# Hyperbolic attention units taken in pairs, with a square root on ScalarE

**Profile.** The page is one execution under the profiler, slowest core; times in us unless marked ns, Lnnn a source line. Parts: engine busy times, 40 slices in busy tenths (PEclk is TensorE's granted clock), DMA queues, the critical chain, the costliest instruction groups (busy, mean ns, idle before and its releaser), DMA issues. The chain is left out here.

```text
span 3832.9 us, 46793 instructions
## 1 busy us (share of the span) xinstructions
PE 2769.4 (72%) x15484; PEld 1192.8 (31%) x15484; DVE 2408.0 (63%) x4599; ACT 2908.4 (76%) x3481; POOL 1929.6 (50%) x1242
## 2 busy tenths in 40 slices
PE   6777687887787878677787767778786745564746
PEld 3444322222222222122222221222221124453635
DVE  6777677777666767457677745767673225546464
ACT  4555598999988899998889899899989933323242
POOL 4555465656755576665555676566656611001010
PEclk9889798898888889789888978889897677676767
DMA  2355801102022110202211020220000030102000
GB/s 78 109 132 134 177 6 21 26 4 46 2 48 42 24 24 4 45 2 48 43 24 24 4 45 2 48 41 12 3 4 5 2 103 23 66 0 66 0 22 22
DMA packets 132035, 146.72 MB, mean 38 GB/s; under 512 B 47232, under 2 KB 116480, under 8 KB 131840
## 3 DMA queue, kind: packets, MB, share of 16 engines
q1 hardware_dynamic: 131840, 144.21, 17.6%
HBM read 91.76 MB, written 52.43 MB: 38 GB/s over the span
## 5 line engine op out<-in xcount | busy, mean ns | idle before, releaser
L1297 DVE TENSOR_REDUCE b_mxp<-b_side 128x1 f32<-128x512 f32 (+3 forms) x1600 | 902.4, 606 | 384.8 <-PE b_side L1056 195.9
L1213 POOL TENSOR_TENSOR b_A<-b_A,b_M 128x1024 f32<-128x1024 f32 (+3 forms) x320 | 646.6, 2033 | 636.9 <-ACT b_A L1168 604.9
L1139 ACT ACTIVATE b_E<-b_score 128x1024 f32<-128x1024 f32 x960 | 850.9, 887 | 117.3 <-PE b_score L1017 63.1
L1198 POOL TENSOR_TENSOR b_EH<-b_A 128x1024 f32<-128x1024 f32 (+3 forms) x320 | 519.0, 1637 | 258.1 <-DVE b_A L1309 258.0
L1037 PE MATMUL b_out<-b_E,b_V 128*17 128x512 f32 (+3 forms) x3840 | 532.9, 630 | 0.1
L1203 POOL TENSOR_TENSOR b_A<-b_A,b_EH 128x1024 f32<-128x1024 f32 (+3 forms) x160 | 408.1, 2550 | 109.7 <-ACT b_EH L1150 109.3
L1056 PE MATMUL b_side<-b_KS,b_QS 102*128 102x512 bf16 (+3 forms) x1040 | 364.5, 380 | 97.5 <-DVE b_mxp L1297 79.9
L1013 PE MATMUL b_score<-b_QS,b_KS 102*128 102x512 bf16 x960 | 310.6, 396 | 164.4 <-ACT b_E L1139 162.4
L1162 ACT ACTIVATE b_A<-b_A,k_eps_dis,k_root 128x512 f32<-128x512 f32 (+3 forms) x640 | 425.6, 739 | 0.0
L1263 DVE TENSOR_TENSOR b_A<-b_A,b_EH 128x1024 f32<-128x1024 f32 (+3 forms) x160 | 214.2, 1339 | 320.8 <-ACT b_EH L1150 320.1
L1309 DVE TENSOR_SCALAR b_A<-b_side 128x512 f32<-128x512 f32 (+3 forms) x640 | 360.3, 602 | 47.9 <-PE b_side L1067 41.3
(11 more groups left out here) (213 smaller groups left out, 4448.7 us busy)
## 6 DMA issues: line engine op xcount, KB each, us to landing
parts<-a_TS SPq DMA_DIRECT2D x32, 768.0 KB
k_QS<-parts SPq DMA_DIRECT2D x48, 256.0 KB
b_QS<-parts SPq DMA_DIRECT2D x48, 256.0 KB
v_dram<-a_V SPq DMA_DIRECT2D x16, 544.0 KB, 3.0
b_V<-v_dram SPq DMA_DIRECT2D x16, 544.0 KB, 4.4
a_X<-x SPq DMA_DIRECT2D x16, 512.0 KB, 7.3
y_dram<-b_YT SPq DMA_DIRECT2D x64, 128.0 KB, 2.0
c_Y<-y_dram SPq DMA_DIRECT2D x4, 2048.0 KB, 8.3
```

Source lines behind the costliest of these rows:

```text
L1139: a.activation(E[:, n % 2, 2 * half:2 * half + 2, c0:QT], score[half][:, :, c0:QT], ACT.Exp).then_inc(e_ready, 1)
L1198: g.tensor_tensor(hyp_tile(EH, n, half), x, x, ALU.mult).then_inc(sq_done, 1)
L1213: ins = g.tensor_tensor(x, x, M[:, hh, c0:QT], ALU.subtract)
L1297: v.tensor_reduce(mxp[:, j * G + h, c:c + 1], src[:, 0:wide], AX_X, ALU.min if g == HYP_G else ALU.max).then_inc(side_free, 1)
```

**Starting point.**

- Median of 3 runs: 3845.24 us (3843.19 to 3846.68)
- Profiled execution: 3834.74 us, span 3832.9 us
- PE busy: 2769.4 us (72%)
- ACT (ScalarE) busy: 2908.4 us (76%)
- DVE (VectorE) busy: 2408.0 us (63%)
- POOL (GpSimd) busy: 1929.6 us (50%)

**Task.**

```python
def _hyp_attn(q, k, v, curv):
    eps = 1e-06
    tq = jnp.sqrt(1.0 / curv + jnp.sum(q * q, axis=-1, keepdims=True))
    tk = jnp.sqrt(1.0 / curv + jnp.sum(k * k, axis=-1, keepdims=True))
    inner = jnp.einsum('bhtd,bhsd->bhts', q, k) - tq * jnp.swapaxes(tk, -1, -2)
    arg = jnp.maximum(-curv * inner, 1.0 + 1e-07)
    dis = jnp.sqrt(1.0 / curv) * jnp.arccosh(arg)
    scores = 1.0 / (eps + dis) + _causal_bias(q.shape[-2], k.shape[-2], q.dtype)
    return jnp.einsum('bhts,bhsd->bhtd', jax.nn.softmax(scores, axis=-1), v)
...
outs.append(_sdpa(q[:, :N1], k[:, :N1], v[:, :N1], 1.0 / math.sqrt(HD)))
outs.append(_hyp_attn(q[:, N1:N1 + N2], k[:, N1:N1 + N2], v[:, N1:N1 + N2], curvature))
qn, kn = ...  # normalized
outs.append(_sdpa(qn, kn, v[:, N1 + N2:], math.sqrt(HD)))
```

**Modification.** Units n = 2m and 2m + 1 form a pair, and each of ScalarE's steps is done for a pair. Off the diagonal (48 pairs) a step is one instruction over both units, 128 x 4096; on the diagonal (32 pairs) it stays one for each unit. The logarithm and exponential for the root become one `Sqrt`, between two loads of a table set. The scaled logarithm is one instruction for each head over both units, in two slots of two heads; for it, the odd unit of a diagonal pair is computed as wide as the even one. A pair has 12 slots: root at 0, ln at 4, scaled ln at 6 and 7, inverse at 9, values at 13. GpSimd goes through a pair as two sums, four squares, four subtractions (the last of the pair before). EH gets two buffers and A four. To make room, the query stacks QS go from four places to three, and their loads, split into halves of the queries, get slots of their own.

```diff
-HYP_FIRST, HYP_LAST = 6, NSLOT - 2
-PERIOD = ("log", "root", "values", "dist", "logdist", "inverse")
+HYP_FIRST, HYP_LAST = 8, NSLOT - 1
+NPAIR = NK // 2
+PERIOD = 12
+STEPS_AT = {"root": 0, "dist": 4, "log0": 6, "log1": 7, "inverse": 9, "values": 13}
+PACE = {"k": 2, "q": 1}
+THIRD = 2 * NP // 3
+LOAD_K = {COS_G: THIRD + 4, HYP_G: 2 * THIRD + 2, MIX_G: 4, STD_G: 18}
+LOAD_Q = {STD_G: (26, THIRD + 2), COS_G: (THIRD + 26, 2 * THIRD + 2), MIX_G: (2 * THIRD + 26, 2), HYP_G: (90, 12)}
...
-            s = where["log", n] - 4 + h // 2
+            s = where["root", n // 2] - 7 + n % 2 * 2 + h // 2
...
-        EH = sb("EH", [P, 1, G, QT])
-        A = sb("A", [P, 3, G, QT])
+        EH = sb("EH", [P, 2, G, QT])
+        A = sb("A", [P, 2, 2, G, QT])
...
-        QS = k["QS"] + [sb(f"QS{i}", [P, G, T], BF16) for i in range(2, NG)]
+        QS = k["QS"] + [sb("QS2", [P, G, T], BF16)]
...
-                def log_of_square(n):
-                    x = hyp_tile(EH, n)
-                    act.wait_ge(sq_done, 2 * n + 2)
-                    a.activation(x, x, ACT.Ln, bias=k["m_one"][:, :]).then_inc(ln1_done, 1)
-
-                def root(n):
-                    x = hyp_tile(EH, n)
-                    act.wait_ge(ln1_done, n + 1)
-                    a.activation(x, x, ACT.Exp, scale=0.5).then_inc(root_done, 1)
...
-                def log_of_distance(n):
-                    act.wait_ge(ln2_done, n + 1)
-                    for h in range(G):
-                        x = A[:, n % 3, h, first_query(*UNITS[n % NU]):QT]
+                def pair_tiles(buf, m):
+
+                    if UNITS[2 * m % NU][1] >= JB * UNITS[2 * m % NU][0]:
+                        return [hyp_tile(buf, 2 * m), hyp_tile(buf, 2 * m + 1)]
+                    return [A[:, m % 2, :, :, :] if buf is A else buf[:, :, :, :]]
+
+                def root(m):
+                    a.preload_act_table_set("sqrt_and_others")
+                    act.wait_ge(sq_done, 2 * (2 * m + 1) + 2)
+                    for x in pair_tiles(EH, m):
+                        ins = a.activation(x, x, ACT.Sqrt, bias=k["m_one"][:, :])
+                    ins.then_inc(root_done, 2)
+                    a.preload_act_table_set("natural_log_exp_and_others")
+
+                def distance(m):
+                    act.wait_ge(sum_dve, 2 * m + 2 + TWO)
+                    act.wait_ge(sum_pool, 2 * m + 2 + TWO)
+                    for x in pair_tiles(A, m):
+                        ins = a.activation(x, x, ACT.Ln)
+                    ins.then_inc(ln2_done, 2)
+
+                def log_of_distance(m, half):
+                    act.wait_ge(ln2_done, 2 * m + 2)
+                    for h in (2 * half, 2 * half + 1):
+                        x = A[:, m % 2, :, h, pair_query(m):QT]
                         ins = a.activation(x, x, ACT.Ln, bias=k["eps_dis"][:, :], scale=k["root"][:, h:h + 1])
                     ins.then_inc(ln3_done, 1)
...
+                for m in range(NPAIR + 1):
+                    old, new = (2 * m - 2, 2 * m - 1), (2 * m, 2 * m + 1)
+                    if m:
+                        for n in old:
+                            add_root(n)
+                    if m < NPAIR:
+                        for n in new:
+                            square(n, 0)
+                            square(n, 1)
+                    if m:
+                        for n in old:
+                            subtract(n, 0)
+                            subtract(n, 1)
...
                 for s in range(SLOTS_ALL):
-                    for what, n in passes.get(s - 1, []):
+                    for what, m in passes.get(s - 1, []):
                         if what == "root":
-                            add_root(n)
+                            add_root(2 * m)
+                            add_root(2 * m + 1)
```

More of the change, by code:

```diff
@@ L78, in stack_rows @@
     return rows
-STACK_ROWS = stack_rows()
-STACK_DMAS = len(STACK_ROWS)
+K_ROWS, Q_ROWS = ([r for r in stack_rows() if r[0] == side] for side in "kq")
+K_DMAS, Q_DMAS = len(K_ROWS), len(Q_ROWS)
 def chain_steps(b, qt):
@@ L93, in hyp_passes, with stack_ready @@
 def hyp_passes():
-    order = [(what, n - 1 if what == "values" else n) for n in range(NK) for what in PERIOD]
-    order.append(("values", NK - 1))
+    order = sorted((PERIOD * m + off, what, m) for m in range(NPAIR) for what, off in STEPS_AT.items())
+    last = order[-1][0]
     at, where = {}, {}
[L98 to L104, removed]
-    return at, where
+    for place, what, m in order:
+        s = HYP_FIRST + place * (HYP_LAST - HYP_FIRST) // last
+        at.setdefault(s, []).append((what, m))
+        where[what, m] = s
+    return at, where
+def stack_ready(b, g, qt):
+    half = qt // 2
+    if b == 0:
+        return LOAD_Q[STD_G][half] + 14 if g == STD_G else 0
+    keys = (b if g in (MIX_G, STD_G) else b - 1) * BSLOT + LOAD_K[g] + 16
+    early = g == HYP_G or (g, half) == (MIX_G, 0)
+    queries = (b if not early or (g, half) == (HYP_G, 1) else b - 1) * BSLOT + LOAD_Q[g][half] + 14
+    return max(keys, queries)
 def side_plan(where):
@@ L115, in side_plan @@
         for h in range(G):
-            s = where["log", n] - 4 + h // 2
+            s = where["root", n // 2] - 7 + n % 2 * 2 + h // 2
             flow[s].append(("take", n, h))
             load[s] += TAKE_US
-        load[where["root", n] + 1] += ADD_US
+        load[where["root", n // 2] + 1 + n % 2] += ADD_US
     for b in range(B):
         for qt in range(NQT):
-            n = b * NU + UNITS.index((qt, 0))
-            s = where["inverse", n - 1] + 3 if n else where["inverse", 0] - 1
-            assert s + 1 <= where["inverse", n] + 1
+            m = (b * NU + UNITS.index((qt, 0))) // 2
+            s = where["inverse", m - 1] + 6 if m else where["inverse", 0] - 3
+            assert s + 1 <= where["inverse", m]
             for h in range(G):
@@ L134, in side_plan @@
                 if g == HYP_G:
-                    s = where["values", b * NU + UNITS.index((qt, kb))] + 2
+                    s = where["values", (b * NU + UNITS.index((qt, kb))) // 2] + 2
                 else:
@@ L154, in side_plan @@
                     some += [("split", b, g, qt)] + [("rows", b, g, qt, hp) for hp in range(MAX_HEADS[g] // 2)]
-                tiles.append((due, g, 0 if b == 0 else free + LOADING[g], some))
+                tiles.append((due, g, stack_ready(b, g, qt), some))
     s, left = 0, EARLY_US
@@ L209, in build_places @@
     return dict(k, KS=[sb(f"KS{i}") for i in range(2)], QS=[sb(f"QS{i}") for i in range(2)],
-                stack_loaded=[sem(f"stack_loaded{i}") for i in range(NG)],
+                k_loaded=[sem(f"k_loaded{i}") for i in range(NG)],
+                q_loaded=[[sem(f"q_loaded{i}_{half}") for half in range(2)] for i in range(3)],
                 v_stored=[sem(f"v_stored{i}") for i in range(2)],
@@ L261, with load_keys, load_queries @@
 PARTS = 64
[L264 to L268, removed]
+def load_keys(sp, k, d, b, g, at, i):
+    _, to, row, rows = K_ROWS[i]
+    part = d["parts_h"][b, 1, G * g:G * g + G, :, :]
+    src = part[:, row:row + rows, :].rearrange("h r t -> r h t")
+    sp.dma_start(k["KS"][at][to:to + rows, :, :], src).then_inc(k["k_loaded"][at], 16)
+def load_queries(sp, k, d, b, g, at, half, i):
+    _, to, row, rows = Q_ROWS[i]
+    t = slice(half * T // 2, (half + 1) * T // 2)
+    part = d["parts_h"][b, 0, G * g:G * g + G, :, t]
+    if rows == HD:
         src = part[:, row:row + rows, :].rearrange("h r t -> r h t")
@@ L271, in load_stack_rows @@
         src = part[:, row, :].partition_broadcast(rows)
-    sp.dma_start(k["KS" if side == "k" else "QS"][at][to:to + rows, :, :], src).then_inc(k["stack_loaded"][at], 16)
+    sp.dma_start(k["QS"][at][to:to + rows, :, t], src).then_inc(k["q_loaded"][at][half], 16)
 NGRP = B * NT // U
@@ L352, in _ @@
                 load_x(2)
-                early = [(g, i) for g in (COS_G, HYP_G) for i in range(STACK_DMAS)]
+                early_k = [(g, i) for g in (COS_G, HYP_G) for i in range(K_DMAS)]
+                early_q = [(g, half, i) for g in (COS_G, HYP_G) for half in range(2) for i in range(Q_DMAS)]
+                first_at = {COS_G: 1, HYP_G: 0}
                 for m in range(NGRP + 2):
@@ L376, in _ @@
                     if m >= NT // U + 3:
[L377 to L381, removed]
+                        for g, i in early_k[:1]:
+                            load_keys(sp, k, d, 0, g, first_at[g], i)
+                        for g, half, i in early_q[:4]:
+                            load_queries(sp, k, d, 0, g, first_at[g], half, i)
+                        early_k, early_q = early_k[1:], early_q[4:]
+                for g, i in early_k:
+                    load_keys(sp, k, d, 0, g, first_at[g], i)
+                for g, half, i in early_q:
+                    load_queries(sp, k, d, 0, g, first_at[g], half, i)
                 for i in range(2):
@@ L835, in block_attend @@
         for g in range(NG):
```

(125 more changed lines are left out.)

89 lines of the change are left out of this document (40 added, 49 removed).

**Estimate beforehand.** ScalarE was taken to set the pace between 480 and 3230 us; it would shed some 200 us, of which about 115 would arrive after losses at the slots and VectorE, giving 3730 us, 3640 to 3840 eight times in ten.

**Effect.** Change in run time: +4.7%.

The changed kernel takes 4026.14 us (median of 4 runs, 4025.39 to 4026.85) against 3845.24: ratio 1.0471, 95% interval 1.0453 to 1.0489. The forecast of 3730 us, 3640 to 3840, lay on the wrong side. The profiled execution has a span of 4025.0 us.

What follows compares the result with a forecast made beforehand.

Steps and rivals of the forecast that it cites:

- ScalarE thus sheds some 200 us: ScalarE's work: 3.6 us less a pair off the diagonal, 173 us over 48 pairs; on it about 30 us over 32.
- I lose about 1 us a pair: ScalarE's slots: the root holds it 6 us, other slots hold no pass, TensorE cannot run far ahead; about 1 us lost a pair.
- GpSimd's subtractions just fit between inverse and values: GpSimd, between ScalarE's inverse and values: four subtractions of 2.359 us must fit there, and just do.
- The strongest way to slower: Root and loads (6.2 us) stall the score banks 3.3 us in all 80 pairs, 264 us against 200 saved; slower overall: 0.20.
- a little more: VectorE, queued behind ScalarE's root: a small further loss beyond the 1 us a pair, given no figure.

**Why the prediction was wrong.**

**The main cause.** Doing each step for a whole pair at one place, on ScalarE and on the engines that follow it, broke the even alternation of one exponential of plain scores and one step of about 2 us; the square root and its table loads did not cause the loss. The proof is two kernels that both have the changed kernel's buffers, loads of the stacks and GpSimd order, both take the root by Ln and Exp, and keep ScalarE busy alike (2820.3 and 2827.2 us). With every step done for the pair in one place (one instruction off the diagonal), one took 4049.9 us; with the steps by unit (only the scaled logarithm over both) and nearly one to a slot, the other took 3733.15. The 317 us between them are for the most part ScalarE's waits for TensorE's scores (377.7 against 154.4 us) and for GpSimd before the values (100.1 against 16.9), 306 together. In the changed kernel some 150 us of the loss lie in the 16 periods that begin with the second, narrow pair of a diagonal.

The times below are medians; the other columns, also in us, come from one profiled execution of each kernel.

| Kernel | time | ScalarE busy | its waits for scores | its waits before the values |
|---|---|---|---|---|
| before | 3845.24 | 2908.4 | 117.3 | 39.9 |
| changed | 4026.14 | 2802.6 | 403.0 | 78.4 |
| changed, without the table loads | 4028.33 | 2585.4 | 428.5 | 257.5 |
| changed, root by Ln and Exp over pairs | 4049.90 | 2820.3 | 377.7 | 100.1 |
| changed, half of the subtractions | 3905.70 | 2802.1 | 365.4 | 2.6 |
| same, without the loads | 3828.11 | 2579.4 | 461.3 | 26.4 |
| ln, inverse, values by unit | 3908.88 | 2806.8 | 353.7 | 3.8 |
| same, without the loads | 3888.78 | 2590.8 | 487.6 | 52.9 |
| Ln and Exp, all steps by unit | 3733.15 | 2827.2 | 154.4 | 16.9 |

Point by point:

- *"ScalarE thus sheds some 200 us."* Right in direction, wrong in size: its busy time fell by 106 us. Off the diagonal a pair gave about 2.4 us of busy time instead of 3.6 (35.6 us a period less 5.0 idle, against 34.8 less 1.8). The durations were foreseen well (square root over 4096 elements 3.709 us for 3.6, loads 1.283 each), but a scaled logarithm over two units took 1.231 us for "about 1.05", and fewer neighbours overlap. In the period of the second diagonal pair, ScalarE's work rose by 1.6 us.
- *"I lose about 1 us a pair", of 3.6 saved, because the root holds ScalarE for 6 us and other slots hold no step.* This is the step that failed. The waits for scores alone grew by 286 us, 3.6 a pair over 80 pairs. The mechanism was named and then under-priced: one period was stepped through and its price used for every pair. It left out that slots without a step still cost what TensorE and VectorE need, that VectorE's adds and TensorE's products come in lumps as well, and the small pairs. In the period of the second diagonal pair ScalarE was idle for 4.4 us of 27.0 before, so there it was hardly a bound to relieve; the period grew to 36.4 us, 12.1 of them idle: 7.5 for scores (3.4 before) and 3.9 for GpSimd (0.6).
- *GpSimd's subtractions just fit between inverse and values.* That held with no margin off the diagonal (10.0 us of waits over 48 pairs) and failed on it: the values of the 16 wide diagonal pairs, with masks on top, waited 62.1 us. It also hid the loads. When the two loads of a pair were taken out, 205 us of ScalarE's work, the time stayed (4028.33), since the values waited 257.5 us for GpSimd. With half of the subtractions gone too, the loads were worth 78 us.
- *The strongest way to slower: root and loads stall the score banks for 264 us, 3910 us.* ScalarE's waits for scores grew by a like amount (286), but not from that source: without the loads the time was the same, and with the root by Ln and Exp over pairs it was 4049.9 us. Against it stood 106 us saved, not 200.
- *VectorE, queued behind the root, loses "a little more".* Released as a pair, VectorE's adds of 128 x 1024 took 2.465 us for 1.496 before, 357.5 us in all for 214.2. Halving their elements took 70 us off them and 38 off the kernel; what the other half holds up was not tested alone.

The Trainium skill, page "ScalarE: Activation LUTs", section "What ACT_TABLE_LOAD costs", gives 1283 ns for a load and about 1380 ns for a drain, 2.66 us a switch. The trace agrees on the load; it shows no drain of that size, as the square root started 1.29 us after the load did. By that page's figure two switches would cost, as an estimate, 5.3 us a pair; here both loads of all pairs together were worth from 0 to 78 us, by what ran beside them.

What stays open: how the waits for scores divide among the merged steps. With ln of the distance, inverse and values by unit and no loads, but the root still one instruction for a pair, the time was 3888.78 us; the arrangement that splits the root as well took 3733.15. It also separates VectorE's two adds and starts the inverse a slot earlier, and no run took these apart. Nor did a run split VectorE's adds or TensorE's products with the values while ScalarE's steps stayed merged, so their share of the 317 us is not known. TensorE's clock is open as well: over the whole execution it was granted 0.816 on average in the kernel of 4049.9 us and 0.860 in that of 3733.15, with 2756.6 and 2680.3 us busy for as many matmuls. Whether the higher clock brought part of the gain or only came with steadier work, no run separates.

**What to carry to other kernels.**

Where an engine serves a short ring of buffers between other engines (two score banks here), what it saves by merging instructions has to be set against what the ring's other engines lose while it is held, and against slots that then hold nothing: compare the longest hold with how far the others can run ahead, not the sums of work. Count the small cases apart, since an engine that bounds the wide units may be idle in the narrow ones. And before pricing an item on one path (table loads), look for the parallel path between the same two points: taking away either one alone may return nothing.

**What the hardware showed unexpectedly.**

A small VectorE operation on SBUF can stretch to the length of the GpSimd operation beside it. VectorE's timeline in the changed kernel, the same three small operations of the row split beside GpSimd's subtractions, and in another such row the first of them, while GpSimd had nothing to do:

```profile
1974.76 2.22 DVE L1384 TENSOR_TENSOR b_mres<-b_mrow,b_mparts 128x8 f32<-128x8 f32 x1
1977.01 2.28 DVE L1386 CAST b_mparts<-b_mres 128x8 bf16<-128x8 f32 x1
1979.32 2.27 DVE L1388 TENSOR_TENSOR b_mparts<-b_mres,b_mparts 128x8 bf16<-128x8 f32 x1
...
1581.56 0.17 DVE L1384 TENSOR_TENSOR b_mres<-b_mrow,b_mparts 128x16 f32<-128x16 f32 x1
```

GpSimd's timeline at the first of these:

```profile
1974.60 9.26 POOL L1312 TENSOR_TENSOR b_A<-b_A,b_M 128x1024 f32<-128x1024 f32 x4 [1.94 <-ACT b_A L1255]
```

A subtraction over 8 elements took 2.22 us, about one of GpSimd's four (9.26 / 4 = 2.3), where 0.17 us was enough, over 16 elements, without one. The Trainium skill, page "SBUF — State Buffer", section "SBUF: two separate sides", says that VectorE operations with two SBUF inputs, or in a 2-port mode, and GpSimd share a pair of ports under an exclusive lock, held for a whole instruction; the two subtractions agree. A cast with one input took 2.28 us here as well, and no run shows its mode.
